# Pairwise-field tower: four of forty fields looked up by one-hot matmuls, products taken in half slots, sums without a halving add

**Profile.** One profiled execution on the slowest core, in us unless ns is written; L12 is line 12 of the kernel. 1 busy time (PEld: TensorE's weight loads), 2 busy tenths in 40 slices (PEclk: granted clock), 3 DMA queues, 4 the chain that ended last, 5 costly groups with the idle time before them and its releaser, 6 DMA issues.

```text
span 922.8 us, 11745 instructions
## 1 busy us (share of the span) xinstructions
PE 705.1 (76%) x4512; PEld 606.9 (66%) x4512; DVE 632.4 (69%) x569; ACT 265.4 (29%) x530; POOL 672.1 (73%) x644
## 2 busy tenths in 40 slices
PE   0156888988589775988679886897759886698877
PEld 0145767876578664877568765786648775687666
DVE  2489796877758595776848676585957759486780
ACT  2543413232221323322132322213222321333301
POOL 6777777777777777777777777777777777777500
PEclk9997997999899997999979997999979999799999
DMA  6785512111121211121121121212111121211100
GB/s 174 180 196 124 154 31 48 35 37 37 37 47 25 47 35 37 36 47 38 23 48 35 38 45 25 49 24 47 35 36 36 41 43 24 48 35 37 34 11 1
DMA packets 70135, 47.94 MB, mean 52 GB/s; under 512 B 15032, under 2 KB 66496, under 8 KB 69952
## 3 DMA queue, kind: packets, MB, share of 16 engines
q1 hardware_dynamic: 49024, 36.59, 15.7%
q0 software_dynamic: 20480, 10.53, 7.6%
q10 hardware_dynamic: 576, 0.07, 0.1%
HBM read 26.15 MB, written 0.01 MB: 28 GB/s over the span
## 4 chain that ended last, share of the span: by engine, by line
POOL 70%; issue 21%; PE 4%; DMA 2%; DVE 1%; ACT 1%; POOLq 0%; ACTq 0%; DVEq 0%
POOL raw L260 70%; DMA raw<-tbl_d,ids_sb 2%; PE h_ps L334 1%; PE z_ps L313 1%; DVE prod L510 1%; PE a_ps L293 1%; PE h_ps L343 0%; DMA ids_sb<-ids_d 0%; PE t_ps L276 0%; ACT vt L404 0%; ACT et L395 0%; DVE hl L480 0%; ACT hl L386 0%; ACT h_sb L428 0%; DVE prod L524 0%
## 5 line engine op out<-in xcount | busy, mean ns | idle before, releaser
L260 POOL DMA_INDIRECT raw<-tbl_d,ids_sb x640 | 671.9, 1050 | 198.6 <-issue 193.5
L293 PE MATMUL a_ps<-w_sb,et 128*128 128x512 f32 (+4 forms) x1152 | 319.2, 389 | 59.9 <-DVE prod L504 30.6
L510 DVE TENSOR_TENSOR prod<-a_ps,vt 128x1024 f32<-128x1024 f32 x256 | 306.4, 1221 | 81.4 <-PE a_ps L293 61.2
L313 PE MATMUL z_ps<-id_sb,prod 128*128 128x128 f32 (+1 forms) x2304 | 323.1, 282 | 0.0
L313 PEld LDWEIGHTS z_ps<-id_sb,prod 128*128 128x128 f32 (+1 forms) x2304 | 280.3, 145 | 32.2 <-issue 4.3
L293 PEld LDWEIGHTS a_ps<-w_sb,et 128*128 128x128 f32 x1152 | 184.0, 203 | 95.9 <-DVE prod L504 41.7
L276 PE MATMUL t_ps<-id_sb,hl 128*128 128x128 f32 x320 | 59.3, 315 | 153.0 <-DVE hl L480 93.2
L504 DVE TENSOR_TENSOR prod<-a_ps,vt 128x896 f32<-128x896 f32 (+1 forms) x128 | 144.5, 1153 | 39.3 <-PE a_ps L293 36.7
L386 ACT ACTIVATE hl<-raw 128x256 fp32r<-128x256 f32 x80 | 33.3, 416 | 473.6 <-DMA raw<-tbl_d,ids_sb 473.5
L276 PEld LDWEIGHTS t_ps<-id_sb,hl 128*128 128x128 f32 x320 | 39.2, 156 | 168.0 <-DVE hl L480 148.1
L480 DVE TENSOR_TENSOR hl<-raw,hl 128x256 fp32r<-128x256 f32 x80 | 33.7, 422 | 123.9 <-ACT hl L386 123.8
(11 more groups left out here) (20 smaller groups left out, 123.6 us busy)
## 6 DMA issues: line engine op xcount, KB each, us to landing
et<-et SPq DMA_DIRECT2D x160, 128.0 KB, 2.6
w_sb<-w_d SPq DMA_DIRECT2D x80, 128.0 KB, 3.2
raw<-tbl_d,ids_sb POOLq DMA_INDIRECT x640, 2.4
w_sb<-w_d SPq DMA_DIRECT2D x20, 112.0 KB, 3.4
w_sb<-w_top_d SPq DMA_DIRECT2D x1, 1792.0 KB, 8.4
w_sb<-w_top_d SPq DMA_DIRECT2D x1, 512.0 KB, 10.2
ids_sb<-ids_d SPq DMA_DIRECT2D x1, 320.0 KB, 3.3
zt<-dense_d SPq DMA_DIRECT2D x8, 16.0 KB
```

Of the source, the lines that this page charges most:

```text
L260: pool.indirect_dma_start(out=raw[:, t % 2, f, :], out_offset=None, in_=tables[f], in_offset=bass.IndirectOffsetOnAxis(ap=ids_sb[:, t, f:f ...
L293: last = mm(a_ps[:, n % 2, column:column + width], et[:, ET_BUF[j // GROUP], j % GROUP, :].bitcast(F32R), w_sb[:, at:at + width].bitcast(F ...
L313: last = mm(z_ps[0:rows, bank, k % 4, :], of, id_sb[:], is_transpose=True, start=e == 0, stop=e == count - 1, skip_group_check=True)
L510: last = tt(prod[:, BUF_OF[k], :, column:column + 32].rearrange("p e (j i) -> p j e i", j=2), a.rearrange("p (j e i) -> p j e i", j=2, e=EMB),
```

**Timings so far.**

- median of 3 runs (lowest to highest): 926.12 us (923.81 to 926.41)
- the profiled execution's own time: 924.57 us
- its span: 922.8 us
- PE busy: 705.1 us, 4512 matmul instructions
- POOL busy: 672.1 us, 640 gathers
- DVE busy: 632.4 us
- ACT busy: 265.4 us
- mean granted TensorE clock: 0.939

**Task.**

```python
e = stack([tbl_f[ids[:, f]] for f in range(40)], axis=1)      # 2048 x 40 x 32
z = einsum('bke,kef,bkf->bk', e[:, I_IDX], W, e[:, J_IDX])    # W: 780 x 32 x 32
h = concatenate([z, dense_ctx], axis=1)                       # 2048 x 796
h = maximum(h @ W_top1 + b_top1, 0.0)                         # 512
h = maximum(h @ W_top2 + b_top2, 0.0)                         # 256
y = h @ W_top3                                                # 2048 x 1
```

**Patch.** The order of the fields is new: 36 are gathered as before, and fields 6, 23, 26 and 30 (`HOT`), of 1000 rows each, are put last. For these, the tables are loaded once, split in high and low. For each 256 rows of the batch and each two of the fields, DVE makes one-hot rows in eight parts of 125 (`hot_rows`, L632: one comparison of `hot_ids` with the partition's number in `rows_sb`), and PE multiplies the table with them (`hot_sources`, L379). That gives the sources in transposed form; ACT copies them to `et_hot` (L541), and PE turns them back for `vt` (`hot_values`, L389; L548 on ACT).

Besides that:

- A slot is now two pieces of 512 columns. `a_ps` has three banks of 512, `multiply` is called twice in a slot, and PE issues the first piece ahead of the sums and the second behind them.
- `HALVED`, `add` and L524 are gone: `sums_of` makes 32 transposes for each of the six large classes.
- The tower runs for each tile, over 128 columns, with all four `h_ps` parts in one go.
- `raw` is a ring of six groups and not two whole tiles; `hl` has one buffer, `et` three; `ids_sb` holds two quarters of the batch. `z` is copied class by class.

```diff
+HOT = (6, 23, 26, 30)
+ORDER = [f for f in range(FIELDS) if f not in HOT] + list(HOT)
+GATHERED = FIELDS - HOTS
+GROUP_SIZE = [GROUP, GROUP, GROUP, GROUP, SMALL - HOTS]
+RAWS, ETS = 6, 3
...
+PIECES, A_BANKS = 2 * SLOTS, 3
-ROWS = [120, 128, 128, 120, 128, 128, 112]
+ROWS = [120, 128, 120, 128, 128, 128, 112]
-HALVED = (1, 2, 4)
...
+HOT_AT = [[-23 + 3 * k for k in range(PARTS)], [1 + 2 * k for k in range(PARTS)]]
...
-                    if t >= 2:
-                        pool.wait_ge(l_split, GROUPS * (t - 2) + g + 1)
-                        pool.wait_ge(v_ready, GROUPS * (t - 2) + g + 1)
-                    for f in range(GROUP * g, GROUP * g + GROUP):
+                    q = GROUPS * t + g
+                    if q >= RAWS:
+                        pool.wait_ge(l_split, q - RAWS + 1)
+                        pool.wait_ge(v_ready, q - RAWS + 1)
+                    for i in range(GROUP_SIZE[g]):
...
+            def hot_sources(c, p, k):
...
+                pe.wait_ge(hot_ready, unit + 1)
+                for i in range(2):
+                    of = table[0:PART, 2 * p + i, k].rearrange("p s e -> p (s e)")
+                    last = mm(o_ps[0:64, i, :], of.bitcast(F32R),
+                              hot[0:PART, unit % HOT_RING, i, :].bitcast(F32R),
+                              start=k == 0 and i == 0, stop=k == PARTS - 1, skip_group_check=True)
+                last.then_inc(hot_read, 1)
...
+            def a_of(x):
+                (t, piece), bank = divmod(x, PIECES), x % A_BANKS
+                s, half = divmod(piece, 2)
+                if x >= A_BANKS:
+                    pe.wait_ge(multiplied, x - A_BANKS + 1)
...
             def sums_of(t, k, places, count):
...
-                    if k in HALVED:
-                        pe.wait_ge(added, len(HALVED) * t + HALVED_BEFORE[k] + 1)
...
-                last = mm(h_ps[:, o, :], w1_sb[0:rows, k, P * of:P * of + P], zt[0:rows, k, :],
-                          start=unit == 0, stop=k == CLASSES - 1, skip_group_check=True)
...
+                for o in (2 * half, 2 * half + 1):
+                    last = mm(h_ps[:, o, :], w1_sb[0:rows, k, P * o:P * o + P], zt[0:rows, k, :],
+                              start=k == 0 and o == 0, stop=k == CLASSES - 1, skip_group_check=True)
...
                 if 0 <= n < END:
-                    a_of(n)
+                    a_of(2 * n)
                 for t, k, places, count in sums_at(n):
                     sums_of(t, k, places, count)
                 for t, g in groups_at(n, T_AT):
                     sources(t, g)
...
+                if 0 <= n < END:
+                    a_of(2 * n + 1)
+                for c, p, k in hot_at(n):
+                    hot_sources(c, p, k)
...
+            def hot_rows(c, p, k):
+
+                unit = PARTS * (2 * c + p) + k
+                dve.wait_ge(hot_ids_in, 16 * (2 * c + p + 1))
+                if unit >= HOT_RING:
+                    dve.wait_ge(hot_read, unit - HOT_RING + 1)
+                nc.vector.tensor_scalar(hot[0:PART, unit % HOT_RING].bitcast(F32R), hot_ids[0:PART],
+                                        rows_sb[0:PART, k:k + 1], None, ALU.is_equal).then_inc(hot_ready, 1)
...
-            def add(n):
-                k = CLASS_OF[n % SLOTS]
-                dve.wait_ge(multiplied, n + 1)
-                halves = prod[:, BUF_OF[k]].rearrange("p (h e) k -> p h (e k)", h=2)
-                tt(halves[:, 0], halves[:, 0], halves[:, 1], ALU.add).then_inc(added, 1)
...
                 if 0 <= n < END:
-                    multiply(n)
-                    s = n % SLOTS
-                    if CLASS_OF[s] in HALVED and s == CLASS_END[CLASS_OF[s]]:
-                        add(n)
-                for t, g in groups_at(n, LO_AT):
+                    multiply(2 * n)
+                    multiply(2 * n + 1)
+                for t, g in groups_at(n, HI_AT):
                     split_low(t, g)
+                for c, p, k in hot_at(n + 1):
+                    hot_rows(c, p, k)
```

More of the change, by code:

```diff
@@ L35 @@
 CLASS_END = [3, 7, 11, 15, 19, 23, 24]
-ROWS = [120, 128, 128, 120, 128, 128, 112]
+ROWS = [120, 128, 120, 128, 128, 128, 112]
 BUF_OF = [0, 1, 0, 1, 0, 1, 2]
-HALVED = (1, 2, 4)
[L41 to L65, removed]
+OWN, CROSS = (0, 2), (1, 3, 4, 5)
@@ L106 @@
 END = TILES * SLOTS
-LAST = END + Y_AT + 1
+LAST = END + Y_AT - SLOTS + 1
 def groups_at(n, at):
@@ L125, in sums_at, with rows_gathered, build @@
     for k in range(CLASSES):
[L126 to L132, removed]
-    return out
-HALVED_BEFORE = [sum(h < k for h in HALVED) for k in range(CLASSES)]
+        count = 8 if k == 6 else EMB
+        for i, at in enumerate(SUM_AT[k]):
+            if (t := tile_at(n, at)) is not None:
+                out.append((t, k, range(count * i // len(SUM_AT[k]), count * (i + 1) // len(SUM_AT[k])), count))
+    return out
+def rows_gathered(q):
+    return 16 * sum(GROUP_SIZE[r % GROUPS] for r in range(q % RAWS, q + 1, RAWS))
 HELD_BEFORE = [4 - CLASSES, 5 - CLASSES, 0, 1, 2, 3, 6 - CLASSES]
-def build(nc, ids, tables, w, dense, w1, b1, w2, b2, w3, ident, out):
+def build(nc, ids, ids_hot, tables, w, dense, w1, b1, w2, b2, w3, ident, pick, rows, out):
     with ExitStack() as ctx:
@@ new lines, in hot_values @@
+            def hot_values(c):
+                for p in range(PAIRS):
+                    pe.wait_ge(hot_in[p], 16 * (c + 1))
+                for h in range(2):
+                    for i in range(HOTS):
+                        last = mm(o_ps[:, 0, P * h + EMB * i:P * h + EMB * i + EMB],
+                                  et_hot[:, i, P * h:P * h + P].bitcast(F32R), pick_sb[:].bitcast(F32R),
+                                  start=h == 0 and i == 0, stop=True, skip_group_check=True)
+                last.then_inc(hot_v_done, 1)
@@ L346, in top2, with top3 @@
+            def top2(t, half):
+                if half == 0:
+                    pe.wait_ge(h1_ready, t + 1)
+                for k in (2 * half, 2 * half + 1):
+                    for o in range(O2):
+                        last = mm(h_ps[:, o, :], w2_sb[:, k, P * o:P * o + P], h1_sb[:, k, :],
+                                  start=k == 0 and o == 0, stop=k == O1 - 1, skip_group_check=True)
+                if half:
                     last.then_inc(top2_done, 1)
-            def top3(c):
-                pe.wait_ge(h2_ready, c + 1)
+            def top3(t):
+                pe.wait_ge(h2_ready, t + 1)
@@ L429, in relu1, with relu2 @@
+            def relu1(t):
+                act.wait_ge(z_read, CLASSES * (t + 1))
+                for o in range(O1):
+                    last = copy(h1_sb[:, o, :], h_ps[:, o, :], ACT.Relu, bias=b1_sb[:, o:o + 1])
                 last.then_inc(h1_ready, 1)
-            def relu2(c):
-                act.wait_ge(top2_done, c + 1)
+            def relu2(t):
+                act.wait_ge(top2_done, t + 1)
                 for o in range(O2):
```

511 lines of the change are left out of this document (313 added, 198 removed).

**Forecast.** Gathers on POOL were taken to bound the kernel before, PE the changed one: a start of 105 us, 15 tiles at 47.4 (711) and a tail of 15 make 831, plus 1.8 around the span: 833 us, range 806 to 882.

**Effect.** Faster: a run takes 7.2% less time than it did.

The changed kernel takes 859.11 us (858.12 to 859.34), against 926.26 us for the kernel before on the same chip: a ratio of 0.9278, 95% interval 0.926 to 0.9296. The forecast was 833 us in a range of 806 to 882. So direction and range held, and the time is 26 us above the forecast.

The account below looks back on a forecast made before the run.

Parts of the forecast that it names:

- Gathers bind before, and adds hold them up.: Kernel before: POOL's 640 gathers set the pace; a gather that begins inside a halving add takes some 1.2 us longer.
- the 64 us of stalls: Kernel before, POOL: 640 gathers cost 864 us against 800 at an undisturbed period of 1.25 us.
- The 58 us for the adds: Kernel before, POOL: the share of the 64 us of stalls from 48 adds at about 1.2 us.
- POOL at 46.3 us a tile, a comparison at 0.1 us.: Changed kernel: 36 gathers at 1.25 us, five low-part passes and eight comparisons at 0.1 each; bounds 45.5 to 50.9.
- PE at 47.4 us a tile.: Changed kernel: PE sets the pace with 46.9 us of work a tile at full clock plus 1% for hand-offs; chance 0.62.
- the rival of wide-priced matmuls: Tower on PE: 76 narrow matmuls a tile cost 0.22 us each like wide ones; tile 55.8, total 959 us; chance 0.05.
- the 1% for hand-offs: Changed kernel's PE: allowance that takes the tile from 46.9 to 47.4 us.
- DVE 11 us a tile under PE, which covers the comparisons.: Changed kernel: DVE needs 34.4 to 36.4 us a tile, and the gap to PE covers the comparisons.
- The third rival: Hand-offs between PE and DVE, with three banks of 512 and two waits a slot, lose 2.5 us a tile: 871; chance 0.13.
- The second rival, the port pair.: Gathers still set the pace, each comparison holding a gather up for its whole length, 0.68 us: 885; chance 0.17.
- The start at 105, 100 to 112.: Time before tile 1 begins on DVE: 105 us, with adds gone, comparisons added and 0.5 MB of tables loaded.
- Last tile and tail, 47.4 + 15 = 62.4.: End of the kernel: a last tile at full pace, then 15 us of transposes, tower, other layers, hand-offs and result's DMA.

Follow-up runs that it names:

- e4: The kernel before with only the halving adds removed (no class halved, 32 sums on PE for each large class), 40 gathers kept: 861.64 us, ratio 0.9323.
- e9: e3 with only the lower 16 of 32 planes summed in classes 1, 3 and 4, no add, output not the reference's: 783.01 us.
- e11: e3 with comparisons two slots ahead of their matmuls instead of one, and group transposes two slots behind the split instead of one: 824.13 us, ratio 0.8908.
- e8: The changed kernel with each comparison made twice into the same buffer, PE released by the second: 896.31 us.
- e5: The changed kernel with classes 1, 3 and 4 halved again by adds on DVE, their sums beginning one slot later: 922.67 us, 0.9982 to before.
- e6: e3 with class 1 halved again by an add on DVE, its sums beginning one slot later: 857.61 us.
- e12: e11 with class 1 halved again by an add on DVE, its sums beginning one slot later: 830.15 us.
- e2: The changed kernel with the four tables' rows dealt so that each partition reads one piece of 1 KB instead of eight of 128 B: 853.36 us.
- e1: The changed kernel with the load of the tower's weights issued on SP behind the one-hot sources' copy instead of ahead of it: 849.52 us.
- e3: The changed kernel with both the weights' load behind the one-hot copy and the tables in pieces of 1 KB: 843.69 us, ratio 0.9111.

**Why the prediction was right or wrong.**

- *Gathers bind before, and adds hold them up.* Right, and shown by e4: the 64 us of stalls that the rows gave are the 63 us of the run. The 58 us for the adds measure 59.4.
- *POOL at 46.3 us a tile, a comparison at 0.1 us.* The price was too high. Gathers are at 968 ns on average against 944 undisturbed, but that is mostly the first tile with the split of `W`: from tile 1 on they are at 467.29 / 491 = 0.952 us. That is 36 x 0.008 = 0.3 us a tile for eight comparisons and five low-part passes, at most 0.04 for a comparison, where the forecast had 1.3 for all. It cost nothing, as POOL had time to spare, and its lead from the start carries it even below its own pace (e9).
- *PE at 47.4 us a tile.* 48.1, off by 0.7. The prices held: tower instructions of 128 columns follow each other at (0.61 - 0.275) / 3 = 0.11 us, so the rival of wide-priced matmuls is out. The error is the 1% for hand-offs (0.5 us), which are at least 0.9 us a tile (48.1 against 47.2 in e11). The rest is 46.9 against 47.2 of work. Clock 1.00, as taken.
- *DVE 11 us a tile under PE, which covers the comparisons.* The size is near (516.6 / 14 = 36.9 us, forecast 34.4 to 36.4), the conclusion wrong: cover on average is no cover in order. The comparisons of e8 and the adds of e5, e6 and e12 cost although DVE was not full, and e11 gained by order alone. The third rival named hand-offs, at a larger size and at another place: three banks were enough, and PE waited for one-hot rows and group transposes.
- *The second rival, the port pair.* What it says happens, in parts. A comparison over 512 columns takes 0.48 us at the least, less than the 0.53 that a product takes for its second 512 columns (1.22 against 0.69), so it takes less time per column. One that lies over the beginning of a gather can lengthen it, by up to 0.24 us (198.19, 1.17 us); 18 of 31 did. One that begins 0.48 to 0.70 us into a gather of usual length is longer itself: all 35 of them end 1.19 us after the gather's start (179.82, 0.71 us). First POOL, then DVE:

```profile
179.35 0.94 POOL L347 DMA_INDIRECT raw<-tbl_d,ids_sb  x1 [0.30 <-issue]
...
198.19 1.17 POOL L347 DMA_INDIRECT raw<-tbl_d,ids_sb  x1 [0.30 <-issue]
```

```profile
179.82 0.71 DVE L632 TENSOR_SCALAR hot<-hot_ids,rows_sb 125x512 fp32r<-125x512 int32 x1
...
198.07 0.48 DVE L632 TENSOR_SCALAR hot<-hot_ids,rows_sb 125x512 fp32r<-125x512 int32 x1
```

  But 85 of 128 comparisons take under 0.49 us though all but two overlap a gather, and the gathers' median interval is still 1.249 us. The Trainium skill (SBUF — State Buffer, Who interferes with whom) has the later of the two blocked until the other is done; the trace agrees that each can block the other, and not that this holds for the whole of either. The estimate worked out from the Trainium skill (VectorE: DVE Perf Modes, What auto-detection actually checks, and the cycle figures beside it), 0.42 us, is 0.06 under the trace's 0.48.
- *The start at 105, 100 to 112.* This is the step that failed: 128.1. I wrote that "0.5 MB of tables is loaded, so I leave 105" and gave the other costs of the start no term. What it cost was issue time on ACT (5.8 us by e2), a small copy behind 2.3 MB in one queue (9.6 by e1), and one-hot rows that are late in the first tile (9.6 by e11, whose time before `o_ps` in that tile is 4.5 us where e3 has 13.8).
- *Last tile and tail, 47.4 + 15 = 62.4.* 56.3: the tail is 14.7, and the last tile 41.6, as it has less of a next tile's work in it (6 group transposes for 18, none of the 16 one-hot matmuls).

The sum closes: 831 forecast; start +23.1, tiles 14 x 0.68 = +9.5, rest -6.1; 857.5 measured. That the range held owes something to luck: it was drawn for rivals in the steady state, and most of the error was the start, for which it had 7 us.

**What to carry to other kernels.**

Before pricing an operation on its own engine, see what it does to the engine that sets the pace: 48 adds on a VectorE with time to spare held the gathers up, and taking them away gave 63 us. Then look at the first tile apart, at the issue time of loads with small pieces and at what stands behind a large transfer in its queue; a steady-state sum says nothing of them. When the pace passes to TensorE, give each of its inputs a slot of lead before trusting "busy 99%": short waits don't appear as idle time. Adding up the times from start to start, by kind of matmul, shows them.

**What the runs showed of the hardware.**

Four loads in pieces of 128 B kept ACT's queue in issue for 17.7 us; pieces of 1 KB took 3.6 us, but the three small loads behind them then took 8.7 us where they had taken 2.8. A comparison with a number per partition over 512 int32 columns ran in 0.48 us, faster than an operation of the same width with an input in PSUM (0.69 us), and took up to 0.72 us beside a gather. A halving add with two inputs in SBUF (2.29 us) lengthened a gather only if it was running when the gather began: 46 such gathers were 1.0 to 2.0 us longer, 44 that were already running were not longer, and no add was.
